# Narrow attention's keys and queries as fp16 products, the keys in the first attention's last period; the binary block's product as two fp16 passes

**Profiler page.** The page is one execution under the profiler, slowest core; times in us unless marked ns, Lnnn a source line. Parts: engine busy times, 40 slices in busy tenths (PEclk is TensorE's granted clock), DMA queues, the critical chain, the costliest instruction groups (busy, mean ns, idle before and its releaser), DMA issues.

```text
span 2246.0 us, 40195 instructions
## 1 busy us (share of the span) xinstructions
PE 2097.9 (93%) x13704; PEld 1146.8 (51%) x13704; DVE 1332.4 (59%) x2699; ACT 1160.1 (52%) x3008; POOL 538.2 (24%) x936
## 2 busy tenths in 40 slices
PE   6899999999899799999999999998879799999998
PEld 3556556566554344555555555554434355555564
DVE  6667677676740656656666566655642466666664
ACT  6666666666312335555555555543322566666651
POOL 4233233232310412222122221212310122222221
PEclk9899999999999999999999999999979999999999
DMA  3222122120211013232223322211200233333211
GB/s 128 60 65 61 44 65 59 46 60 15 87 76 62 20 61 88 73 92 74 76 84 73 93 73 72 68 36 48 109 23 1 57 80 76 75 78 76 60 50 38
DMA packets 181413, 144.91 MB, mean 65 GB/s; under 512 B 158123, under 2 KB 166571, under 8 KB 171235
## 3 DMA queue, kind: packets, MB, share of 16 engines
q1 hardware_dynamic: 180770, 142.40, 22.6%
q10 hardware_dynamic: 448, 0.03, 0.0%
HBM read 102.29 MB, written 2.10 MB: 46 GB/s over the span
## 4 chain that ended last, share of the span: by engine, by line
PE 66%; DVE 14%; ACT 11%; issue 7%; POOL 2%; DMA 1%; DVEq 0%; ACTq 0%; POOLq 0%; SPq 0%
PE bank L84 18%; PE bank L85 18%; PE bank L86 18%; ACT m_E L506 3%; PE bank L1897 3%; PE bank L1543 2%; DVE m_Sm L939 2%; ACT m_arena L378 2%; DVE m_x L990 2%; ACT m_arena L485 1%; DVE m_A L984 1%; PE bank L1443 1%; DVE m_nmax L956 1%; ACT m_arena L476 1%; ACT m_arena L477 1%
## 5 line engine op out<-in xcount | busy, mean ns | idle before, releaser
L885 DVE TENSOR_TENSOR m_arena<-bank,m_arena 128x512 f16<-128x512 f32 x320 | 221.1, 691 | 470.9 <-ACT m_arena L485 470.5
L84 PE MATMUL bank<-m_input_parts,m_arena 128*128 128x512 f16 x1088 | 416.7, 383 | 9.9 <-DVE m_arena L885 2.6
L86 PE MATMUL bank<-m_input_parts,m_arena 128*128 128x512 f16 x1088 | 415.9, 382 | 0.0
L85 PE MATMUL bank<-m_input_parts,m_arena 128*128 128x512 f16 x1088 | 415.9, 382 | 0.0
L1002 POOL TENSOR_TENSOR m_E<-m_E,m_rinv 128x512 f32<-128x512 f32 (+1 forms) x192 | 172.2, 897 | 802.8 <-DVE m_rinv L970 802.8
L506 ACT ACTIVATE m_E<-m_Sm,m_nmax 128x64 f32<-128x64 f32 (+1 forms) x512 | 185.4, 363 | 281.2 <-DVE m_nmax L960 148.8
L485 ACT ACTIVATE m_arena<-bank 128x512 f16<-128x512 f32 x320 | 189.2, 591 | 234.6 <-PE bank L86 234.1
L84 PE MATMUL bank<-m_wo_t,m_A 128*128 128x512 f16 x768 | 292.0, 380 | 0.0
L85 PE MATMUL bank<-m_wo_t,m_A 128*128 128x512 f16 x768 | 291.9, 380 | 0.0
L86 PE MATMUL bank<-m_wo_t,m_A 128*128 128x512 f16 x768 | 291.7, 380 | 0.0
L84 PE MATMUL bank<-m_arena,m_input_parts 128*128 128x128 f16 (+1 forms) x768 | 186.7, 274 | 9.0 <-DVE m_arena L890 8.2
(11 more groups left out here) (281 smaller groups left out, 4163.6 us busy)
## 6 DMA issues: line engine op xcount, KB each, us to landing
m_raw<-a_q SPq DMA_DIRECT2D x24, 1024.0 KB, 5.0
m_raw<-a_o SPq DMA_DIRECT2D x24, 1024.0 KB, 5.0
m_raw<-a_k SPq DMA_DIRECT2D x9, 1024.0 KB, 5.3
m_raw<-a_v SPq DMA_DIRECT2D x9, 1024.0 KB, 5.1
m_bias_in<-bias SPq DMA_DIRECT2D x64, 128.0 KB, 2.1
m_arena<-f_w SPq DMA_DIRECT2D x3, 1024.0 KB, 7.4
m_PT<-m_split SPq DMA_TRANSPOSE x174, 3.0
m_x<-x SPq DMA_DIRECT2D x2, 1024.0 KB, 7.1
```

What stands on the lines that cost most here:

```text
L84: pe.matmul(out, lhs[0], rhs[0], start=first, stop=False)
L85: pe.matmul(out, lhs[0], rhs[1], start=False, stop=False)
L86: return pe.matmul(out, lhs[1], rhs[0], start=False, stop=last)
L885: ins = dve.tensor_tensor(self.dest(name, part, 1), self.shaped(name, bank[m % 2][:, :]), self.dest(name, part, 0), ALU.subtract)
```

**Starting point.**

- median of three executions: 2252.61 us
- the profiled execution, its own time: 2247.84 us
- its span from first to last instruction: 2246.0 us
- TensorE matmul busy: 2097.9 us (93%)
- VectorE busy: 1332.4 us (59%)
- ScalarE busy: 1160.1 us (52%)
- GpSimd busy: 538.2 us (24%)
- mean granted TensorE clock: 0.983 of full speed
- chain that ended last, on TensorE: 66%

**Computes.**

```python
def _L0_ffn_ref(x, weight, bias, gate_w, in_channel_scale, out_channel_scale):
    xf = x.reshape(-1, H)
    routing = softmax(xf @ gate_w.T, axis=1)          # 8 experts
    in_scale = routing @ in_channel_scale
    out_scale = routing @ out_channel_scale
    wb = ste_sign(weight)                             # -1, 0, 1
    return (xf * in_scale @ wb.T * out_scale + bias).reshape(B, S, -1)

def _L1_xattn_ref(text, features, Wq, bq, Wk, bk):
    Q = jnp.einsum('btx,dx->btd', text, Wq) + bq
    K = jnp.einsum('bpx,dx->bpd', features, Wk) + bk
    scores = jnp.einsum('btd,bpd->btp', Q, K) / sqrt(512)
    return jnp.einsum('btp,bpd->btd', softmax(scores, axis=-1), features)

x = x + _L0_xattn_ref(_layernorm(x), ctx_4096, ...)   # 32 heads in 8 groups
x = x + _L0_ffn_ref(_layernorm(x), ...)
x = x + _L1_xattn_ref(_layernorm(x), ctx_4096, ...)
x = x + _L1_ffn_ref(_layernorm(x), ...)
```

**Modification.**

- The keys of the narrow attention (eight groups `x_key` 0 to 7) are made in slots 3 to 7 of the first attention's last period, each as four `mm3` of fp16 parts into bank 1, from the context's parts that the first attention already holds. The weights of keys and queries are two more slabs ("x", "y") of the first attention's slab pipeline, in its period 7 and in its last period.
- The queries are `mm3` of fp16 parts. The transposed input's high part is written by ScalarE, its low part by one more VectorE operation for each tile (`dve_step`, t >= 3).
- The binary block's product is two fp16 passes with signs in fp16. Its input `y` is now made by VectorE, its high part by ScalarE, its low part by GpSimd, and the product comes one step later in the loop. A scale from the sum of squares of `ics` goes into `y`, and its inverse into the output.
- The context is loaded after the binary block's last tile, into another place; the fp32 transposed context and the fp32 weights are no longer loaded.
- The binary block turns its input through one bank in place of two (`turns = 1`).

```diff
+            keys = t == 8 and self.layer == 0
+            if keys and slot in (3, 4, 5, 6):
+                out.append(("x_key", slot - 3))
             if ok(b - 1) and not self.by_dma(t, b - 1):
                 out.append(("turn", b - 1))
+            if keys and slot == 7:
+                out.append(("x_key", 5))
             if todo:
                 out.append(("tile", todo.pop(0), slot // 4))
             if ok(b - 2):
                 out.append(("mix", b - 2))
+            if keys and slot == 6:
+                out.append(("x_key", 4))
             if t == 8 and slot > 0:
                 out.append(("f_logit", slot - 1))
             if t == 8 and slot in (5, 6):
                 out.append(("f_gate" if slot == 5 else "f_route", 0))
             if ok(b - 3):
                 out.append(("out", b - 3))
+            if keys and slot == 7:
+                out.append(("x_key", 6))
             if t == 8:
                 out.append(("f_turn", slot))
+            if keys and slot == 7:
+                out.append(("x_key", 7))
...
+        self.turns = 1
+        self.w, self.lt = self.take([KC, D]), self.take([D])
+        self.signs = self.take([2 * D]).bitcast(FP16).rearrange("p (c n) -> p c n", c=KC)
         self.ics, self.ocs = self.take([D])[0:E8], self.take([D])[0:E8]
         self.rt = self.take([TOK])[0:E8]
         self.z, self.e, self.nm, self.sm = self.take([64]), self.take([64]), self.take([8]), self.take([8])
-        self.yt, self.osc = self.take([2, KC, P]), self.take([2, D])
+        self.y = self.xn.rearrange("p a (c n) -> p a c n", c=KC)
+        self.parts = self.take([3 * D]).bitcast(FP16).rearrange("p (a i c n) -> p a i c n", a=3, i=2, c=KC)
+        self.osc, self.sc = self.take([2, D]), self.take([4])
...
     def pool(self, pool):
-        for t in range(TILES):
-            self.next.pool_step(pool, t)
+        s = self.s
+        for i in range(TILES + 2):
+            if i < TILES:
+                pool.wait_ge(*s["y_hi"].by(i + 1))
+                pool.tensor_tensor(self.parts[:, i % 3, 1], self.y[:, i % 2], self.parts[:, i % 3, 0],
+                                   ALU.subtract).then_inc(s["y_lo"].sem, 1)
+            if i >= 2:
+                self.next.pool_step(pool, i - 2)
...
     def act(self, act):
         s = self.s
-        for i in range(TILES):
+        for i in range(TILES + 2):
             if i == 1:
                 self.exps(act, 1)
             if i == 2:
                 self.keep(act, 1)
-            act.wait_ge(*s["outsc"].by(i + 1))
-            act.wait_ge(*s["x"].by(i - 1))
-            act.activation(self.osc[:, i % 2, :], self.out_bank(i), ACT.Copy).then_inc(s["out_s"].sem, 1)
-            if i >= 3:
-                self.next.act_step(act, i - 1)
-        self.next.act_step(act, TILES - 1)
+            if i < TILES:
+                act.wait_ge(*s["y"].by(i + 1))
+                act.wait_ge(*s["main"].by(i - 2))
+                act.activation(self.parts[:, i % 3, 0], self.y[:, i % 2], ACT.Copy).then_inc(s["y_hi"].sem, 1)
+            if 1 <= i <= TILES:
+                j = i - 1
+                act.wait_ge(*s["outsc"].by(j + 1))
+                act.wait_ge(*s["x"].by(j - 1))
+                act.activation(self.osc[:, j % 2, :], self.out_bank(j), ACT.Copy).then_inc(s["out_s"].sem, 1)
+            if i >= 4:
+                self.next.act_step(act, i - 2)
     def dve(self, dve):
         k, s, bank, ch = self.k, self.s, self.k.bank, self.ch
@@ -1400,14 +1492,18 @@
                 self.route(dve, 1)
             if i < TILES:
                 dve.wait_ge(*s["insc"].by(i + 1))
-                dve.wait_ge(*s["main"].by(i - 1))
-                dve.tensor_tensor(self.yt[:, i % 2], self.xtf[:, :, i * P:(i + 1) * P],
-                                  bank[4 + i % 2][:, :].rearrange("p (c n) -> p c n", c=KC), ALU.mult).then_inc(s["y"].sem, 1)
+                if i == 0:
+                    dve.wait_ge(*s["norm"].by(3))
+                dve.wait_ge(*s["y_lo"].by(i - 1))
+                dve.scalar_tensor_tensor(out=self.y[:, i % 2], in0=bank[4 + i % 2][:, :].rearrange("p (c n) -> p c n", c=KC),
+                                         scalar=self.sc[:, 1:2], in1=self.xtf[:, :, i * P:(i + 1) * P],
+                                         op0=ALU.mult, op1=ALU.mult).then_inc(s["y"].sem, 1)
             if i >= 2:
                 j = i - 2
                 dve.wait_ge(*s["main"].by(j + 1))
                 dve.wait_ge(*s["out_s"].by(j + 1))
-                dve.tensor_tensor(self.osc[:, j % 2, :], self.main_bank(j), self.osc[:, j % 2, :], ALU.mult).then_inc(ch.sem, 1)
+                dve.scalar_tensor_tensor(out=self.osc[:, j % 2, :], in0=self.main_bank(j), scalar=self.sc[:, 2:3],
+                                         in1=self.osc[:, j % 2, :], op0=ALU.mult, op1=ALU.mult).then_inc(ch.sem, 1)
                 dve.wait_ge(*ch.next())
                 dve.wait_ge(*s["xb"].by(j + 1))
                 dve.tensor_tensor(k.x[:, j, :], k.x[:, j, :], self.osc[:, j % 2, :], ALU.add).then_inc(s["x"].sem, 1)
@@ -1419,7 +1515,7 @@
         pe.wait_ge(*self.att.s["xadd"].by(UNITS))
         pe.wait_ge(*s["w"].by(48))
         pe.wait_ge(*s["sign"].by(KC))
-        for i in range(TILES + 1):
+        for i in range(TILES + 2):
             if i == 3:
                 self.turn_route(pe, 1)
             if i < TILES:
@@ -1430,18 +1526,22 @@
                     ins = pe.matmul(bank[4 + i % 2][:, c * P:(c + 1) * P], self.ics[:, c * P:(c + 1) * P], self.rt[:, tok],
                                     start=True, stop=True)
                 ins.then_inc(s["insc"].sem, 1)
-                pe.wait_ge(*s["out_s"].by(i - 1))
-                if i == 0:
+            if 1 <= i <= TILES:
+                j = i - 1
+                pe.wait_ge(*s["out_s"].by(j - 1))
+                if j == 0:
+                    pe.wait_ge(*self.next.s["proj_s"].by(8))
                     pe.wait_ge(*s["xt_s"].by(TILES))
                     pe.wait_ge(*s["lg_s"].by(TILES))
-                pe.matmul(self.out_bank(i), self.rt[:, tok], self.ocs, start=True, stop=True).then_inc(s["outsc"].sem, 1)
-            if i >= 1:
-                j = i - 1
-                pe.wait_ge(*s["y"].by(j + 1))
+                pe.matmul(self.out_bank(j), self.rt[:, j * P:(j + 1) * P], self.ocs, start=True, stop=True).then_inc(s["outsc"].sem, 1)
+            if i >= 2:
+                j = i - 2
+                pe.wait_ge(*s["y_lo"].by(j + 1))
                 pe.wait_ge(*s["x"].by(j - 1))
                 for c in range(KC):
-                    ins = pe.matmul(self.main_bank(j), self.yt[:, j % 2, c, :], self.w[:, c, :],
-                                    start=c == 0, stop=c == KC - 1)
+                    pe.matmul(self.main_bank(j), self.parts[:, j % 3, 0, c, :], self.signs[:, c, :], start=c == 0, stop=False)
+                    ins = pe.matmul(self.main_bank(j), self.parts[:, j % 3, 1, c, :], self.signs[:, c, :],
+                                    start=False, stop=c == KC - 1)
                 ins.then_inc(s["main"].sem, 1)
                 if j >= 2:
...
-        self.xtf = k.arena[:, 0:8192].rearrange("p (c n) -> p c n", c=KC)[:, :, TOK:2 * TOK]
-        self.K, self.Q = v(8192, [KC, TOK]), v(12288, [KC, TOK])
-        self.ctx_t = k.joint_parts[:, 0:2 * KC * TOK].bitcast(FP32).rearrange("p (c n) -> p c n", c=KC)
-        self.wk, self.wq = (k.raw[:, i, :].rearrange("p (c n) -> p c n", c=KC) for i in range(2))
-        self.ctx = k.wo_f.rearrange("p (t n) -> p t n", t=TILES)
+        self.Q = v(8192, [KC, TOK])
+        self.K = k.joint_parts[:, 0:2 * KC * TOK].bitcast(FP32).rearrange("p (c n) -> p c n", c=KC)
+        self.parts = k.arena[:, 0:8192].bitcast(FP16).rearrange("p (c j i n) -> p c j i n", c=KC, j=2, i=2)[:, :, 1]
+        self.ctx = v(12288, [TILES, D])
         self.b = k.small
     def sp(self, sp):
         d, s = self.dram, self.s
-        sp.wait_ge(*self.ffn.att.s["xadd"].by(UNITS))
-        for dst, src in ((self.ctx_t[:, :, :], d["ctx_t"]), (self.wk[:, :, :], d["wk"]), (self.b[:, 0:4], d["bk"]),
-                         (self.wq[:, :, :], d["wq"]), (self.b[:, 4:8], d["bq"]), (self.ctx, d["ctx"])):
-            sp.dma_start(dst, src).then_inc(s["w"].sem, 16)
+        sp.wait_ge(*self.ffn.s["x"].by(TILES))
+        sp.dma_start(self.ctx, d["ctx"]).then_inc(s["w"].sem, 16)
+
+    def keep_turned(self, act, t):
+        k, s = self.k, self.s
+        act.wait_ge(*s["xt"].by(t + 1))
+        act.activation(self.parts[:, :, 0, t * P:(t + 1) * P], k.bank[self.low_bank + t % 2][:, :].rearrange("p (c n) -> p c n", c=KC),
+                       ACT.Copy).then_inc(s["xt_hi"].sem, 1)
+
+    def dve_step(self, dve, t):
+        k, s = self.k, self.s
+        super().dve_step(dve, t)
+        if 3 <= t:
+            own = slice((t - 3) * P, (t - 2) * P)
+            dve.wait_ge(*s["xt_hi"].by(t - 2))
```

(107 more changed lines are left out.)

99 lines of the change are left out of this document (60 added, 39 removed).

**Predicted.** TensorE was taken to set the pace where the change acts. Keys -28, queries -7, binary block -10 and last period +15 gave -30 us, so 2222 us, with 8 in 10 between 2210 and 2235.

**Effect.** New time over old: 0.989, so faster.

The changed kernel takes 2232.2 us (median; 2226.56 to 2236.48) against 2255.92 us before (2251.99 to 2259.79): a ratio of 0.989, with a 95% interval of 0.9869 to 0.9911. The profiled executions took 2247.84 and 2228.59 us, with spans of 2246.0 and 2226.4 us.

The account below looks back on a forecast made before the run.

Parts of the forecast that it names:

- Keys and queries, 35 us less at the narrow attention: Narrow attention: removing the fp32 keys saves 28 us, and making the queries 96 fp16 passes of 20.6 us saves 7 more.
- The keys' passes cost 20.6 us less about 7 of idle time that they fill: First attention's last period: the keys' 96 passes add 20.6 us, of which TensorE's idle time can take about 7.
- The extra weight slabs add about 2 us: First attention's last period: two more slabs of 2048 columns add about 2 us to an already full engine chain.
- The binary block, 10 us less: Binary block: 1 us saved on each of eight tiles, 3 us lost at hand-over, about 5 us regained from slow clock.
- a pace of 5 us a tile: Binary block: TensorE would need 4.1 us a tile, but VectorE's work and semaphore gaps make it 5 us.
- 8 less 3: Binary block: 1 us saved on each of eight tiles, less 3 us for the first tile's three-engine hand-over.
- The 3 us for the first tile's hand-over: Start of the binary block: the three-engine hand-over of the first tile costs 3 us more.
- The slow clock at the block's start would give back 5 us if the keys kept TensorE busy: Binary block's start: two tiles had begun at clock 0.71; about 5 us return if the keys keep TensorE busy.
- The context's later load hides: The context, loaded later, has the queries and scores, over 25 us, to hide behind.
- The way to the other side: VectorE waits keep the clock low through block and queries: 53 us of matmul take 88, time 2257 us; slower, chance 0.03.

**Why the prediction was nearly right, and which term was not.**

The forecast was 30 us less, 2222 us. The kernel took 2232.2 us against 2255.92, 24 us less, and 21.8 us less in the stretches that the change touches. The main cause of the gain is that cheaper fp16 passes took the place of fp32 products on TensorE. The keys' 64 fp32 matmul instructions (28 us) became 96 fp16 passes that cost 13.4 us in the first attention's last period. The binary block became 15.0 us shorter, its steady tiles 4.25 to 4.34 in place of 6.01 us each, and the queries 5.5 us. The main cause of what is missing is the preparation of two more weight slabs, 12.9 us.

- **Keys and queries, 35 us less at the narrow attention: nearly right.** It was 33.5 us, from 57.19 to 23.66.
- **The keys' passes cost 20.6 us less about 7 of idle time that they fill: right.** Made after the binary block instead, the keys made the last period 13.4 us shorter and the projections 20.7 us longer, so that their place hides 7.3 us. With both slabs left out, the last period was 13.75 us longer than before.
- **"The extra weight slabs add about 2 us": this step failed.** They cost 12.9 us. Without the preparation of either slab, period 7 was 4.24 us shorter and the last period 8.62. The queries' slab alone costs 8.7: ScalarE takes 1.9 us to square its 2048 columns, with its copies for the next units behind it, and TensorE waits 1.97 us for it; the sum then lies in the bank of the first logits, which wait 2.76 us more until VectorE, busy with another tile's statistics and scores, has read it. During these waits TensorE's clock fell to 1.2 GHz (granted clock 0.50 for 10.2 us), and a dozen output passes started 0.43 in place of 0.22 us apart. Without this slab the clock stayed full there. With the sum in a bank of its own the 2.76 us went and the slow part shrank to 3.4 us, together 4.7 us by the trace; the timed kernel was no faster. The Trainium skill, "PSUM — Partial Sum Buffer", under "PSUM bank collisions raise a hardware error", says to guard PSUM with semaphores by bank (more finely, by bank and group of 32 partitions) and not by address. By that rule another column of the same bank would not have done; no run here tried one. The keys' slab costs the other 4.2, in period 7: TensorE works there 0.7 us more and waits 3.3 us more (1.4 for the squares and 1.9 for a key's low part). The forecast gave no row for its 2 us, and one slab's squares, high part and low part alone take 1.9, 2.0 and 2.35 us; but most of the cost is who stood behind them in order.
- **The binary block, 10 us less: it was 15.0, and the reason given was wrong.** VectorE was to set a pace of 5 us a tile. The steady tiles took 4.25 to 4.34 us, close to the 4.1 that had been worked out for TensorE; without VectorE's added 0.68 us a tile they took 4.21. VectorE's work for a tile had been put at 3.8 + 0.7 us, but the window of 27 us behind the 3.8 also held part of a shorter tile: it was 3.49 us before and 4.11 to 4.20 after, less than TensorE's. If half of the time at half clock is taken off, as passes took twice their time there (an estimate), the block went from 47.5 to 36.0 us, 11.5 less, where 8 less 3 had been forecast. The 3 us for the first tile's hand-over did not show: in the same count the part up to the narrow attention's first transpose went from 19.6 to 15.2 us.
- **The slow clock at the block's start would give back 5 us if the keys kept TensorE busy: it gave 3.4, and by luck.** It was low for 13.7 us before and 6.8 in the changed kernel. It fell in all eight traces, with the wait before the last logits taken away too, and in the other six kernels with the fp16 block it stayed low for 10 to 20 us and the block took 41.0 to 45.5 us, with nearly the same instructions. In the last period, on the other hand, the keys did keep the clock up where it had fallen before, and the queries' slab brought 10.2 us of slow clock; over all six stretches it is low for 17.1 us before and after.
- **The context's later load hides: right.** No wait of TensorE in the projections or at the mix is put down to it.

As a sum: -30 forecast, +10.9 for the slabs, -5 for the block, +1.5 at the narrow attention and +0.8 of rounding and small terms gives -21.8. The missed term was half made good by another that was missed the other way, so that the time fell 3 us inside the end of the range is partly luck. The way to the other side, a clock that stays low through block and queries, did not come about: of these 63 us some 7 were at half clock. Its price was also too low: the ratio 6.04 / 3.63 is that of a product of which only the first 4.8 us ran at half clock; whole passes took twice the time (0.43 for 0.22 us), so that 53 us would have cost 53 more and not 35.

**What to carry to other kernels.**

Work moved into a stretch where TensorE idles costs its own time less the idle time in its places, and that can be read from the trace; but price what it brings along (here weights to square, scale and split) by what stands behind it in each engine's order and by the buffer that it shares, not by its own length. A matmul that writes a small sum into a shared bank makes the next writer of that bank wait for the sum's reader (2.76 us here), and idle time can cost more than itself when the clock falls behind it (4.7 us of waits stood in a cost of 8.7 here). Measure the pace of a loop, and each engine's work in one turn of it, from one transpose or other fixed event to the next: a window of round length gave 3.8 us for 3.49, and an engine that is 97% busy need not set the pace. When two kernels differ by 1%, first compare how long the clock was low in each.

**What the runs showed of the hardware.**

- The granted clock fell to 0.50 around the last logits in each of the eight traces, from 0.3 us before their start to 5.0 us after it (latest with ScalarE's order changed). In the ten us before them TensorE had idled 3.3 us in the kernel before, with a single wait of 1.9 us, and only 0.6 us with ScalarE's order changed. In most of the traces small fp32 products (128 x 8 logits and products of 8 rows) run as it falls; whether they or the idle time make it fall is open. The clock stayed low for 13.7 us before (612.3 to 625.9), 6.8 in the changed kernel (644.0 to 650.8), 17.1 without the low part and 20.5 with ScalarE's order changed, though the instructions are nearly the same. Why it is so long in one and so short in another is open. The Trainium skill, "TensorE: Matmul & The Clock Gate", under "What's actually happening", says that the number of slow matmuls at a kernel's start differs between runs of one kernel. No kernel here has two traces of this stretch; but the mean granted clock did differ between executions of one kernel, from 0.979 to 0.983 in the changed kernel and from 0.974 (2240.65 us) to 0.982 (2225.10 us) with ScalarE's order changed.
- fp16 passes of 512 columns started 0.215 us apart at full clock, 12 in 2.6 us. The same page, under "Back-to-back issue gap", has 512 / 2.4 + 2.5 ns for a single gap, which is 215.8 ns; the trace agrees, in long rows of passes too.
- Two kernels with nearly the same block differ in it by up to 6.2 us, and half of their slow time explains that to within 0.7 us (an estimate): 35.3 to 36.0 us are left in six of the seven, and 34.3 in the one without VectorE's low part.
